# A recommendation tower: the last stack's layers in other PSUM banks and split in two parts, and the identity made before the gathers

## What was changed

For the last stack alone, the turn of the extra features moves up, behind the last burst but one, and its first output of layer 1 is begun ahead of the last burst, over three of its five tiles. Behind the last burst the cross features are turned, the other three outputs are begun, and then all four are ended with the cross tile and the last z tile; layer 2 is begun over three of four tiles and ended with the fourth. These steps write to the six banks of `ps_t` (the extra turn, the first output of layer 1 and y keep `ps_x`); a step in `ps_t` waits for all products instead of for the step before. On GpSimd the identity is made before the wait for the ids, and not after the first gathers.

```diff
--- before.py
+++ after.py
@@ -71,6 +71,16 @@
 K_ORDER = (*range(ZFULL), EXTRA_BANK, CROSS_BANK)
 
 LAG = 3
+
+
+LAST = STACKS - 1
+H1_BEGIN, H1_END = (*range(ZFULL - 1), EXTRA_BANK), (CROSS_BANK, ZFULL - 1)
+H2_BEGIN, H2_END, H2_ORDER = (0, 1, 2), (3,), (0, 1, 2, 3)
+TAIL = [("cross turn", LAST), ("h1 begin", LAST, 1), ("h1 begin", LAST, 2), ("h1 begin", LAST, 3),
+        ("h1", LAST, 0), ("h1", LAST, 1), ("h1", LAST, 2), ("h1", LAST, 3),
+        ("h2 begin", LAST, 0), ("h2 begin", LAST, 1), ("h2", LAST, 0), ("h2", LAST, 1), ("y", LAST)]
+TAIL_BANK = {("cross turn", LAST): 0, ("h1", LAST, 1): 1, ("h1", LAST, 2): 2, ("h1", LAST, 3): 3,
+             ("h2", LAST, 0): 4, ("h2", LAST, 1): 5}
 TOWER = [("extra",), ("cross turn",), ("h1", 0), ("h1", 1), ("h1", 2), ("h1", 3), ("h2", 0), ("h2", 1), ("y",)]
 
 TURN_AT = {4: 0, 5: 6, 6: 13, 7: 19, 8: 25, 9: 31, 10: 37, 11: 42}
@@ -144,7 +155,11 @@
             order.append(event)
             if event[0] != "burst":
                 continue
-            if event[1] % (2 * BURSTS) == 2 * BURSTS - 1:
+            if event[1] == CHUNKS * BURSTS - 2:
+                assert not towers and turned == ALL_QUADS
+                order.append(("extra", LAST))
+                continue
+            if event[1] % (2 * BURSTS) == 2 * BURSTS - 1 and event[1] != CHUNKS * BURSTS - 1:
                 towers.extend((step[0], event[1] // (2 * BURSTS), *step[1:]) for step in TOWER)
             if may_turn(c, u):
                 turn()
@@ -179,11 +194,11 @@
                 if c > 0 or n % 2 == 0:
                     break
         assert n == CROSS
+    order.append(("h1 begin", LAST, 0))
     users += 2 * LAG
     settle(CHUNKS, 0)
-    while towers:
-        tower()
-    return order
+    assert not towers
+    return order + TAIL
 
 
 
@@ -193,7 +208,10 @@
 USERS = [e for e in ORDER if e[0] in ("unit", "cross")]
 SLOT = {e: n % TSLOTS for n, e in enumerate(USERS)}
 BEFORE = {e: USERS[n - TSLOTS] if n >= TSLOTS else None for n, e in enumerate(USERS)}
+
 AUX = {e: n for n, e in enumerate(e for e in ORDER if e[0] in ("turn", "extra", "cross turn", "h1", "h2", "y"))}
+SHARED = [e for e in AUX if e not in TAIL_BANK]
+AUX_BEFORE = {e: SHARED[n - 1] if n > 0 else None for n, e in enumerate(SHARED)}
 
 
 def program(nc, ids, dense, tables, kg, kc, w1, w2, columns, y):
@@ -285,6 +303,10 @@
 
             return z_tile(1 + n, s)
 
+        def aux_bank(event):
+
+            return ps_t[:, TAIL_BANK[event], :] if event in TAIL_BANK else ps_x[:]
+
         block = ctx.enter_context(nc.Block())
 
         @block.sync
@@ -346,13 +368,12 @@
                             bass.IndirectOffsetOnAxis(ap=ids_sb[:, c // 2, n:n + 1], axis=0),
                         ).then_inc(landed, 16)
 
-            pool.wait_ge(ids_in[0], 16)
-            gather(0)
             nc.gpsimd.memset(ident[:], 1.0).then_inc(ones_set, 1)
             pool.wait_ge(ones_set, 1)
             nc.gpsimd.affine_select(out=ident[:], in_=ident[:], compare_op=ALU.is_equal, fill=0.0, base=0,
                                     pattern=[[-1, P]], channel_multiplier=1).then_inc(consts_set, 1)
-            for g in range(1, ALL_QUADS):
+            pool.wait_ge(ids_in[0], 16)
+            for g in range( ALL_QUADS):
                 if g == 2 * QUADS:
                     pool.wait_ge(ids_in[1], 16)
                 gather(g)
@@ -361,8 +382,11 @@
         def _(pe):
             def aux_free(event):
 
-                if AUX[event] > 0:
-                    pe.wait_ge(aux_emptied, AUX[event])
+                if event in TAIL_BANK:
+                    pe.wait_ge(product_ready, CHUNKS * NU)
+                    pe.wait_ge(cross_product_ready, CHUNKS * CROSS)
+                elif AUX_BEFORE[event] is not None:
+                    pe.wait_ge(aux_emptied, AUX[AUX_BEFORE[event]] + 1)
 
             def turn(g):
                 rows, landed, count = rows_of(g)
@@ -385,8 +409,9 @@
             def turn_cross(s):
                 pe.wait_ge(cross_summed, 2 * 2 * CROSS * (s + 1))
                 aux_free(("cross turn", s))
+                bank = aux_bank(("cross turn", s))
                 for t in range(STILES):
-                    ins = pe.transpose(ps_x[:, t * P:(t + 1) * P], cross_sb[:, s % 2, t, :], ident[:])
+                    ins = pe.transpose(bank[:, t * P:(t + 1) * P], cross_sb[:, s % 2, t, :], ident[:])
                 ins.then_inc(aux_filled, 1)
 
             def slot_free(user):
@@ -443,26 +468,34 @@
                                         start=(pair == 0), stop=(pair == ZGROUPS // 4 - 1))
                 ins.then_inc(sums_done, 1)
 
-            def layer1(s, n):
-                aux_free(("h1", s, n))
-                for k in K_ORDER:
+            def layer1(s, n, tiles):
+
+                if tiles[0] == K_ORDER[0]:
+                    aux_free(("h1", s, n))
+                bank = aux_bank(("h1", s, n))
+                for k in tiles:
                     if n == 0 and k < ZFULL:
                         pe.wait_ge(z_copied, (2 * s + 1) * ZFULL + k + 1)
                     elif n == 0:
                         turn_of_k = ("extra", s) if k == EXTRA_BANK else ("cross turn", s)
                         pe.wait_ge(aux_emptied, AUX[turn_of_k] + 1)
-                    ins = pe.matmul(ps_x[:], w1_sb[:, k, n * P:(n + 1) * P], z_tile(k, s),
-                                    start=(k == K_ORDER[0]), stop=(k == K_ORDER[-1]))
-                ins.then_inc(aux_filled, 1)
-
-            def layer2(s, n):
-                aux_free(("h2", s, n))
-                for k in range(H1 // P):
+                    ins = pe.matmul(bank, w1_sb[:, k, n * P:(n + 1) * P], z_tile(k, s),
+                                    start=(k == tiles[0] == K_ORDER[0]), stop=(k == tiles[-1] and tiles != H1_BEGIN))
+                if tiles != H1_BEGIN:
+                    ins.then_inc(aux_filled, 1)
+
+            def layer2(s, n, tiles):
+
+                if tiles[0] == 0:
+                    aux_free(("h2", s, n))
+                bank = aux_bank(("h2", s, n))
+                for k in tiles:
                     if n == 0:
                         pe.wait_ge(aux_emptied, AUX[("h1", s, k)] + 1)
-                    ins = pe.matmul(ps_x[:], w2_sb[:, k, n * P:(n + 1) * P], h1_sb[:, k, :],
+                    ins = pe.matmul(bank, w2_sb[:, k, n * P:(n + 1) * P], h1_sb[:, k, :],
                                     start=(k == 0), stop=(k == H1 // P - 1))
-                ins.then_inc(aux_filled, 1)
+                if tiles[-1] == H1 // P - 1:
+                    ins.then_inc(aux_filled, 1)
 
             def layer3(s):
 
@@ -490,12 +523,16 @@
                     turn_extra(event[1])
                 elif event[0] == "cross turn":
                     turn_cross(event[1])
+                elif event[0] == "h1 begin":
+                    layer1(LAST, event[2], H1_BEGIN)
                 elif event[0] == "h1":
                     if event == ("h1", 0, 0):
                         pe.wait_ge(weights_in, WEIGHTS)
-                    layer1(event[1], event[2])
+                    layer1(event[1], event[2], H1_END if event[1] == LAST else K_ORDER)
+                elif event[0] == "h2 begin":
+                    layer2(LAST, event[2], H2_BEGIN)
                 elif event[0] == "h2":
-                    layer2(event[1], event[2])
+                    layer2(event[1], event[2], H2_END if event[1] == LAST else H2_ORDER)
                 elif event[0] == "y":
                     layer3(event[1])
 
@@ -574,7 +611,7 @@
 
             def copy_turned(event, bank):
                 filled(event)
-                act.copy(turned_sb[:, bank - ZFULL, :], ps_x[:]).then_inc(aux_emptied, 1)
+                act.copy(turned_sb[:, bank - ZFULL, :], aux_bank(event)).then_inc(aux_emptied, 1)
 
             def copy_z(k):
                 c, tile = divmod(k // ZBURSTS, ZFULL)
@@ -597,7 +634,7 @@
 
             def relu(event, out, bias):
                 filled(event)
-                act.activation(out, ps_x[:], ACT.Relu, bias=bias).then_inc(aux_emptied, 1)
+                act.activation(out, aux_bank(event), ACT.Relu, bias=bias).then_inc(aux_emptied, 1)
 
             def store_y(s):
                 filled(("y", s))
```

## What the kernel has to compute

```python
e = jnp.stack([tbl_0[ids[:, 0]], ..., tbl_31[ids[:, 31]]], axis=1)        # 2048 x 32 x 64
z = jnp.sum(e, axis=-1)
outer = jnp.einsum('bpd,pde,bpe->bp', e[:, II, :], kernels, e[:, JJ, :])  # 496 pairs i < j
h = jnp.concatenate([z, outer, dense_ctx], axis=1)                        # 544 wide
h = jnp.maximum(h @ W_top1 + b_top1, 0.0)                                 # 512
h = jnp.maximum(h @ W_top2 + b_top2, 0.0)                                 # 256
y = h @ W_top3
```

## Where the time went without the edit

| what | value |
|---|---|
| median time of 3 runs | 868.45 us (868.43 to 868.64) |
| the profiled execution: its time / its span | 867.19 us / 865.5 us |
| busy share of the span: PE / DVE / ACT / POOL | 94% / 73% / 64% / 56% |
| chain that ended last: PE / POOL / issue / ACT | 92% / 4% / 2% / 1% |
| mean granted TensorE clock | 0.991 of full; 1.00 from 800 to 838 us, 0.97 from 838 us to the end |
| ids on their way | 0.81 to 2.79 us |
| extra features of the last stack: transposes / copy, in the chain | 0.60 us at 829.17 / 0.59 us at 829.79 |
| cross features of the last stack: transposes / copy, in the chain | 0.64 us at 830.52 / 0.59 us at 831.19 |
| last sum of a cross product on ScalarE | ends at 829.1 us |
| last copy, of y, on ScalarE | 0.27 us at 862.81 |

### Profiler output for the unedited kernel

One profiled execution on the slowest core, in us unless ns is written; L12 is line 12 of the kernel. 1 busy time (PEld: TensorE's weight loads), 2 busy tenths in 40 slices (PEclk: granted clock), 3 DMA queues, 4 the chain that ended last, 5 costly groups with the idle time before them and its releaser, 6 DMA issues.

```text
span 865.5 us, 20848 instructions
## 1 busy us (share of the span) xinstructions
PE 816.3 (94%) x7232; PEld 493.0 (57%) x7232; DVE 632.1 (73%) x644; ACT 557.3 (64%) x4221; POOL 484.0 (56%) x518
## 2 busy tenths in 40 slices
PE   0489999999999999999999999999999999999977
PEld 0246566666665656566666655656556665555532
DVE  0358888888888876778788877687778887765710
ACT  0054998777776766567877765567677775565541
POOL 6777777777777547772477547771477636000000
PEclk9889999999999999999999999999999999999999
DMA  3456111111111101110011101110011101000000
GB/s 80 147 173 190 28 27 29 28 27 29 30 27 29 22 16 28 29 27 9 17 29 29 23 17 28 27 29 8 17 28 28 27 14 26 1 2 2 1 1 0
DMA packets 22554, 28.77 MB, mean 33 GB/s; under 512 B 10785, under 2 KB 11569, under 8 KB 22449
## 3 DMA queue, kind: packets, MB, share of 16 engines
q0 software_dynamic: 16384, 16.81, 10.9%
q1 hardware_dynamic: 6032, 10.62, 3.7%
q10 hardware_dynamic: 32, 0.01, 0.0%
HBM read 27.40 MB, written 0.01 MB: 32 GB/s over the span
## 4 chain that ended last, share of the span: by engine, by line
PE 92%; POOL 4%; issue 2%; ACT 1%; DMA 1%; DVE 0%; DVEq 0%; POOLq 0%
PE ps_t L414 41%; PE ps_z L441 20%; PE ps_t L430 13%; PE ps_x L454 8%; PE ps_x L374 4%; PE ps_x L463 3%; POOL x_rows L344 3%; POOL octet L344 2%; ACT cross_product L594 0%; ACT h_sb L600 0%; DMA x_rows<-tbl,ids_sb 0%; PE ps_x L389 0%; PE ps_x L382 0%; DMA ids_sb<-ids 0%; PE ps_x L473 0%
## 5 line engine op out<-in xcount | busy, mean ns | idle before, releaser
L594 ACT ACTIVATE cross_product<-cross_product 128x64 f32<-128x64 f32 x2048 | 490.3, 243 | 11.5 <-DVE cross_product L544 7.7
L532 DVE TENSOR_TENSOR product<-ps_t,x_sb 128x1024 f32<-128x1024 f32 x320 | 379.7, 1216 | 152.2 <-PE ps_t L414 152.2
L344 POOL DMA_INDIRECT x_rows<-tbl,ids_sb x384 | 362.3, 944 | 207.0 <-issue 109.4
L414 PE MATMUL ps_t<-x_sb,k_sb 64*128 64x256 f32 x3072 | 388.5, 391 | 2.7 <-DVE cross_product L544 2.0
L594 ACT ACTIVATION_READ_ACCUMULATOR cross_product<-cross_product 128x1 f32 x2048 | 387.7, 189 | 0.0
L414 PEld LDWEIGHTS ps_t<-x_sb,k_sb 64*128 64x128 f32 x3072 | 282.7, 187 | 124.6 <-issue 42.0
L441 PE MATMUL ps_z<-product,selector 128*32 128x256 f32 x3072 | 186.3, 383 | 1.7 <-DVE product L529 1.7
L544 DVE TENSOR_TENSOR cross_product<-ps_t,octet 128x1024 f32<-128x1024 f32 x128 | 155.2, 1213 | 6.1 <-PE ps_t L430 4.3
L441 PEld LDWEIGHTS ps_z<-product,selector 128*32 128x32 f32 x3072 | 90.2, 110 | 99.1 <-issue 46.0
L344 POOL DMA_INDIRECT octet<-tbl,ids_sb x128 | 121.0, 945 | 42.1 <-issue 38.2
L430 PE MATMUL ps_t<-kc_sb,x_sb 64*128 64x512 f32 x512 | 136.2, 611 | 0.0
(11 more groups left out here) (27 smaller groups left out, 145.6 us busy)
## 6 DMA issues: line engine op xcount, KB each, us to landing
k_sb<-kg SPq DMA_DIRECT2D x12, 512.0 KB, 4.4
x_rows<-tbl,ids_sb POOLq DMA_INDIRECT x384
octet<-tbl,ids_sb POOLq DMA_INDIRECT x128, 2.5
kc_sb<-kc SPq DMA_DIRECT2D x4, 512.0 KB, 5.7
w_sb<-w SPq DMA_DIRECT2D x1, 1280.0 KB, 10.1
w_sb<-w SPq DMA_DIRECT2D x1, 512.0 KB, 10.9
y<-y_sb ACTq DMA_DIRECT2D x16, 0.5 KB
ids_sb<-ids SPq DMA_DIRECT2D x1, 192.0 KB, 5.2
```

The lines of the kernel that those rows point to most:

```text
L344: nc.gpsimd.indirect_dma_start(rows[:, t, f * D:(f + 1) * D], None, tables[4 * q + f], bass.IndirectOffsetOnAxis(ap=ids_sb[:, c // 2, n:n ...
L414: ins = pe.matmul(ps_t[:, bank + side, h * CHUNK:(h + 1) * CHUNK], k_sb[rows, u, h, :], x_row(c, left // 2)[rows, :], start=True, stop=True)
L532: ins = dve.tensor_tensor(product[:, v % PSLOTS, :, :], terms, right.to_broadcast([P, 4, CHUNK]), ALU.mult)
L594: ins = act.activation(terms, terms, ACT.Copy, accum_out=cross_sb[:, s % 2, c % 2 * TILES + t, at:at + 1])
```

## Forecast, written ahead of the run

Bound, where the change acts, by TensorE and ScalarE taking turns. Last ReLU 8.5 us earlier plus 0.3 us of last layer make 8.8; with 0.7 at the start, 9.5 us: 868.45 to 859.0 us, range 857.2 to 861.0.

## Measured

New time over old: 0.9888, so faster.

The kernel takes 858.98 us (median of 4 runs, 857.50 to 859.11) against 868.48 us before (868.43 to 868.64): ratio 0.9888, 95% interval 0.9876 to 0.9901, 9.5 us less. The profiled execution took 859.11 us, with a span of 857.4 us.

What follows compares the result with a forecast made beforehand.

Steps and rivals of the forecast that it cites:

- The wait behind each output: Last stack's layers: about 0.3 us of drain, then a 0.69 us ReLU while TensorE stands still for the same PSUM bank.
- the last layer: End of the kernel: half of the last layer, 0.3 us, now comes before the last ReLU.
- The work moved into the idle time before the last burst: TensorE, idle from its last unit at 825.6 until 827.24, gets three tiles; with the burst, busy until about 830.5.
- The sum of TensorE's queue: From 826.0: 28 tiles 24.1 us, last burst 1.93, cross transposes 0.6; ends near 852.6, last ReLU starts near 852.9.
- The transposes of the extra features: Before the last burst: the extra transposes push TensorE's last units back about 0.4 us, to 826.0.
- the drain of 0.3 us: Behind the last stack's layer tiles: about 0.3 us of drain beyond 0.86 us a tile.
- The copy of the extra features: On ScalarE ahead of the cross sums: their end moves from 829.1 to near 829.7, hidden behind TensorE's work until about 830.5.
- The identity: At the start, in GpSimd's chain of gathers: making it while the ids are on their way gives 0.7 us.
- The risk that was named: Granted clock of the last 26 us falls to half: some 26 us more, near 885 us; chance of slower 0.02.

## Review

### Why the prediction was right

The forecast was 859.0 us: 8.8 us less at the end and 0.7 us less at the start. Measured were 858.98 us, 9.5 us less. By the traces 8.72 us are gained at the end and 0.66 to 0.75 us at the start, so the mechanism and both sizes were right. That the time was met within 0.02 us is luck: the four runs lie between 857.50 and 859.11 us, and small slips, named below, offset each other. The main cause of the gain is that the last tower no longer shares one PSUM bank. TensorE stood still behind each layer output until ScalarE had emptied the bank, and where each output has a bank to go to it does not. A kernel with the banks alone, in which every layer runs whole and behind the last burst, has a tail (from the start of the last burst but one to the copy of y) of 34.19 us, against 41.03 us before and 32.31 us with the whole change: 6.84 of 8.72 us.

- The wait behind each output, forecast as about 0.3 us of drain (what an output of five tiles takes in the chain, 4.57 us, beyond five times the 0.86 us of a tile) and 0.69 us of ReLU, was right. Outputs of layer 1 came 5.34 us apart before and 4.29 us apart with the banks alone, so 1.05 us each. Five such waits, 5.2 us, with 1.4 us of the copies of the turned features (from the end of the last burst to the first layer tile it was 2.66 us before and 1.26 us with the banks alone) and 0.2 us of the last layer make the 6.8 us. The Trainium skill, PSUM — Partial Sum Buffer, "🎯 Summary: rules for kernel authors", asks for a different bank where PSUM is read while a matmul runs; the trace of the kernel after agrees, with ScalarE reading one bank from 843.21 to 843.90 us while TensorE's chain runs on in the others without a gap.

- The work moved into the idle time before the last burst was the smaller term. Alone, with the later layers still in one bank, it takes 2.34 us off the tail, and on top of the banks 34.19 - 32.31 = 1.88 us. On top of the banks that is nearly all the wait of 1.66 us that TensorE had for the last products; alone it also takes away one of the two waits for the copies of the turned features.

- The sum of TensorE's queue was right because nothing else held it. The forecast put the last ReLU at 852.9 us. In the profiled execution it starts at 853.50 us, but there the burst that opens the tail is itself 0.62 us later than before (822.40 against 821.78 us), because a fall of the clock near 90 us took more than the start had gained; less that, it is 852.88 us.

- Two small terms were mis-sized. The transposes of the extra features, moved ahead of the last units, cost 0.59 us and not 0.4 (the chain before already had 0.60 us for them), and the last layer gained 0.22 us (0.66 to 0.44 us) and not 0.3. Another slip all but made up for them: the drain of 0.3 us was added behind the 24.1 us of layer tiles, and the chain has 24.25 us for them with the drain in it, 0.15 us less in all; the last burst takes 1.86 us in the chain and not 1.93. The tail shrank by 8.72 us where 8.8 were forecast.

- The copy of the extra features did delay ScalarE's backlog of cross sums, as forecast: the last cross sum ended at 830.2 us, 829.6 less the same 0.62 us, where 829.7 was forecast. TensorE was at its last burst until 831.4 us, so it cost nothing.

- The identity, forecast at 0.7 us, gave 0.75 us at the gathers and 0.62 us where TensorE takes the chain over. With it put back, those transposes start 0.55 us later. What reaches the end is seen better at the start of the last burst but one: with the identity moved it comes 0.74 or 0.75 us earlier in three pairs of traces that are alike in the clock near 90 us (821.03 and 821.04 against 821.78 us, 822.63 against 823.37 us), and 0.66 us earlier in a fourth, once the unequal slow stretch is taken off. The times alone, 0.8 to 1.2 us longer with it put back at like mean clock, could not settle it; runs of one kernel at like mean clock differ among themselves by up to 0.4 us.

- The risk that was named, a clock at half through the whole tail, did not come: the chain shows a tile of layer work each 0.86 us to the end. What the forecast did not name is a fall of the clock near 90 us, which only some executions have. The profiled execution of the kernel after has it (16 matmul records took 3.59 us), that of the kernel before has not (2.26 us), and so it hides 1.3 us of the gain between the two spans. By the mean clock of each run it is likely in both medians, and then left their difference alone.

- Not needed for the gain are five of the six splits. With only the first output begun early, and outputs 1 to 3 of layer 1 (output 1 ahead of the end of output 0) and both of layer 2 whole, the tail is 32.30 us. A whole output whose awaited tile comes last gives the same cover: three or four tiles take 2.6 to 3.4 us, and a drain and ReLU about 1.0 us.

### What to carry to other kernels

At the end of this kernel, where nothing is left to interleave with, the chain of layers through one PSUM bank paid a drain and an eviction for each output, 1.05 us each; banks that earlier stages no longer used took that away with no further change of order. Look for such banks first. Put the tile that depends on the step before at the end of each accumulation; splitting the accumulation in the queue was then worth something only where it filled an idle stretch that was there already, as before the last burst (1.88 us). And compare stretches of the traces and not only spans: two executions of like work differed by 1.3 us by a fall of the clock far from the change.

### What was not expected of the hardware

TensorE waits for ScalarE and VectorE near 88 us, and the wait is 2.0 us long in the kernel before, the kernel after and the four others that were run, since none of the changes touches that part. In the profiled executions of the kernel before, of the one with the banks alone and of the one with the work ahead of the last burst alone, the granted clock stayed at full behind it. In those of the kernel after, of the one with the identity put back and of the one with a single split layer it fell from 2.4 to 1.2 GHz. Windows of the kernel with the identity back:

```profile
88.00:90.00 2.00, 0.49 (x4) 0.47 (x6) 1.76 (x2) 2.00 (x19) 1.46 (x2) 1.00 0.18 32
90.00:92.00 2.00, 2.00 (x15) 1.18 (x12) 2.00 (x3) 2.00 (x18) 1.39 (x3) 0.75 0.09 22
92.00:94.00 2.00, 2.00 (x18) 0.79 (x20) 1.99 (x2) 2.00 (x18) 1.70 (x2) 0.50 0.16 33
```

TensorE resumes at 89.51 us here and at 89.59 us in the kernel before. The same wait at nearly the same time led to a fall in one and not in the other. In the kernel with the identity back, the next sixteen and thirty-two matmul records took 2.91 and 2.86 us, against 2.27 and 1.86 us in the kernel with the banks alone: 1.64 us. The Trainium skill, TensorE: Matmul & The Clock Gate, "What's actually happening", says that what sets the clock doesn't start anew with the kernel, and that the point of the change varies from run to run for that reason. It says so of the change to the full clock; these traces fit it for the fall, but no run here shows the reason.

Within each kernel the times fall in two groups by their mean granted clock, 1.3 to 1.8 us apart. That this one fall is what parts them is likely, not shown: the profiled executions fit it (867.19, 859.59 and 864.10 us without the fall, 859.11, 860.07 and 859.31 us with it), but of the other runs only the mean clock is known.
